# Second norm's rows as half precision pairs, turned by a transposing transfer, with the router one step later

### What does this kernel compute?

```
x1 = x + tanh(g_xattn) * attention(layernorm(x), ctx)
xf = layernorm(x1)                       # second norm, 8192 rows of 256
logits = xf @ w_g.T                      # router, 8 experts
top_logits, top_idx = top_k(logits, 2)
probs = softmax(top_logits)
h = square(relu(buf @ c_fc))             # buf: rows of xf by expert, up to a capacity
out = x1 + tanh(g_ffn) * sum(probs * (h @ c_proj)[their places])
```

### What was edited?

The second norm's rows are kept as a half precision high part (ScalarE) and a low part (GpSimd, `low_x2`). One transposing transfer from SyncE turns both into `x2T`, which has two buffers now. TensorE takes three products (high by high, low by high, high by low) in half precision for each half of the features, one step later than the router stood before; the weights of the router are split once at the start and scaled by `WS`, and VectorE scales the logits back as it keeps them. TensorE's transposes `turn_x2` and ScalarE's copy out of PSUM are gone.

```diff
@@ -160,7 +160,9 @@
         mv2 = sa("mv2", [P, 2])
         rstd2 = sa("rstd2", [P, 1])
         xn2 = sa("xn2", [P, 2, D])
-        x2T = sa("x2T", [P, DC, P])
+        x2_hl = sa("x2_hl", [P, 2, 2, D], F16)
+        x2T = sa("x2T", [P, 2, 2 * DC, P], F16)
+        wg_hl = sa("wg_hl", [P, 2, DC, E], F16)
         var_e = sa("var_e", [P, GB])
         var_e2 = sa("var_e2", [P, 1])
         mhalf = sa("mhalf", [P, GB])
@@ -191,7 +193,9 @@
         pT_ps, pT_hi, pT_lo, rinv_done = sem("pT_ps"), sem("pT_hi"), sem("pT_lo"), sem("rinv_done")
         o_ps, o_done, oT_ps, oT_done = sem("o_ps"), sem("o_done"), sem("oT_ps"), sem("oT_done")
         y_ps, x1_done, st2_done, xn2_done = sem("y_ps"), sem("x1_done"), sem("st2_done"), sem("xn2_done")
-        x2T_ps, x2T_done, lg_ps, lg_done = sem("x2T_ps"), sem("x2T_done"), sem("lg_ps"), sem("lg_done")
+        x2_hi, x2_lo, lg_ps, lg_done = sem("x2_hi"), sem("x2_lo"), sem("lg_ps"), sem("lg_done")
+        x2T_in = [sem(f"x2T_in{i}") for i in range(2)]
+        wg_hi, wg_lo = sem("wg_hi"), sem("wg_lo")
         x1_out = [sem(f"x1_out{i}") for i in range(2)]
         xn2_out = [sem(f"xn2_out{i}") for i in range(2)]
         zero_out = sem("zero_out")
@@ -215,7 +219,7 @@
 
             return not isint(k) or (8 * k + r - lag >= 0 and 8 * k + r - lag < B)
 
-        LAGS = 3
+        LAGS = 4
 
         def schedule(eng, step):
 
@@ -325,6 +329,13 @@
                     if valid(k, r, -1):
                         n = (r + 1) % WR
                         sp.dma_start(wp_raw[:, n], piece_of(k, r + 1)[0]).then_inc(wp_in[n], 16)
+                if valid(k, r, 3):
+                    b = (r - 3) % 2
+                    sp.wait_ge(x2_hi, cnt(k, r - 3))
+                    sp.wait_ge(x2_lo, cnt(k, r - 3))
+                    if valid(k, r, 5):
+                        sp.wait_ge(lg_ps, cnt(k, r - 5))
+                    sp.dma_start_transpose(x2T[:, b], x2_hl[:, b].rearrange("p h d -> p (h d)")).then_inc(x2T_in[b], 16)
                 if valid(k, r, 2):
                     b = r % 2
                     row = (8 * k + r - 2) * S
@@ -343,6 +354,8 @@
 
             schedule(sp, step)
             for b in range(2):
+                sp.wait_ge(x2T_in[b], 16 * (B // 2))
+            for b in range(2):
                 sp.wait_ge(wp_out[b], 16 * (B // 2))
                 sp.wait_ge(x1_out[b], 16 * (B // 2))
                 sp.wait_ge(xn2_out[b], 16 * (B // 2))
@@ -418,7 +431,17 @@
             add_xb(0, 0)
             low_part(0, 4, 0)
 
+            def low_x2(k, r):
+
+                b = r % 2
+                pool.wait_ge(x2_hi, cnt(k, r))
+                if r >= 2:
+                    pool.wait_ge(x2T_in[b], 16 * (r // 2))
+                pool.tensor_tensor(x2_hl[:, b, 1], xn2[:, b], x2_hl[:, b, 0], ALU.subtract).then_inc(x2_lo, 1)
+
             def step(k, r):
+                if valid(k, r, 3):
+                    low_x2(k, r - 3)
                 for base in at(r, -1):
                     rstd_in(k, base)
                 if valid(k, r, 2):
@@ -511,8 +534,12 @@
                 act.wait_ge(shift2_done, cnt(k, r))
                 if not isint(k) or r >= 2:
                     act.wait_ge(xn2_out[b], 16 * (4 * k + r // 2))
-                    act.wait_ge(x2T_ps, cnt(k, r - 2))
+                    act.wait_ge(x2_lo, cnt(k, r - 2))
                 act.activation(xn2[:, b], x1[:, b], ACT.Identity, bias=shift2[:, 0:1], scale=rstd2[:, 0:1]).then_inc(xn2_done, 1)
+                act.wait_ge(xn2_done, cnt(k, r))
+                if r >= 2:
+                    act.wait_ge(x2T_in[b], 16 * (r // 2))
+                act.activation(x2_hl[:, b, 0], xn2[:, b], ACT.Copy).then_inc(x2_hi, 1)
 
             def high_piece(k, r):
 
@@ -537,6 +564,8 @@
             prep(0, 0, 3)
             norm_out(0, 4, range(GB))
             weights(0, 0)
+            act.wait_ge(wo_in, 32)
+            act.activation(wg_hl[:, 0], wg_sb[:, :, :], ACT.Copy, scale=WS).then_inc(wg_hi, 1)
             prep(0, 4, 0)
             weights(0, 1)
 
@@ -551,9 +580,6 @@
                         i = act.activation(oT[64 * half:64 * half + 64], ps_o[0:64, :].rearrange("p (q v s) -> p v q s", q=4, v=V4)[:, 2 * half:2 * half + 2],
                                            ACT.Copy)
                     i.then_inc(oT_done, 1)
-                if valid(k, r, 3):
-                    act.wait_ge(x2T_ps, cnt(k, r - 3))
-                    act.activation(x2T[:, :, :], ps_m[:, D:2 * D].rearrange("p (c n) -> p c n", c=DC), ACT.Copy).then_inc(x2T_done, 1)
                 if valid(k, r, 1):
                     high_piece(k, r - 1)
                 if not at(r, 3):
@@ -712,29 +738,26 @@
             def project_o(k, r):
                 pe.wait_ge(oT_done, cnt(k, r))
 
-                if not isint(k) or r >= 2:
-                    pe.wait_ge(x2T_done, cnt(k, r - 2))
                 if not isint(k) or r >= 1:
                     pe.wait_ge(x1_done, cnt(k, r - 1))
                 else:
                     pe.wait_ge(bias_sum, 1)
-                if not isint(k) or r >= 3:
-                    pe.wait_ge(lg_done, cnt(k, r - 3))
+                if r >= 4:
+                    pe.wait_ge(lg_done, cnt(k, r - 4))
                 for v in range(2):
                     i = pe.matmul(ps_m[:, 0:D], oT[:, v].rearrange("p q s -> p (q s)"), wo_sb[:, v], start=(v == 0), stop=(v == 1))
                 i.then_inc(y_ps, 1)
 
-            def turn_x2(k, r):
+            def route(k, r):
+                pe.wait_ge(x2T_in[r % 2], 16 * (r // 2 + 1))
+                if r >= 1:
+                    pe.wait_ge(lg_done, cnt(k, r - 1))
+                else:
+                    pe.wait_ge(wg_lo, 1)
                 for c in range(DC):
-                    i = pe.transpose(ps_m[:, D + c * P:D + (c + 1) * P], xn2[:, r % 2, c * P:(c + 1) * P], ident)
-                i.then_inc(x2T_ps, 1)
-
-            def route(k, r):
-                pe.wait_ge(x2T_done, cnt(k, r))
-                if not isint(k) or r >= 1:
-                    pe.wait_ge(lg_done, cnt(k, r - 1))
-                for c in range(DC):
-                    i = pe.matmul(ps_m[:, D:D + E], x2T[:, c], wg_sb[:, c], start=(c == 0), stop=(c == DC - 1))
+                    for a, w in ((0, 0), (0, 1), (1, 0)):
+                        i = pe.matmul(ps_m[:, D:D + E], x2T[:, r % 2, a * DC + c], wg_hl[:, w, c], start=(c == 0 and a == 0 and w == 0),
+                                      stop=(c == DC - 1 and a == 1))
                 i.then_inc(lg_ps, 1)
 
             def step(k, r):
@@ -748,14 +771,6 @@
                     turn_p(k, r)
                 if valid(k, r, 1):
                     turn_o(k, r - 1)
-                if valid(k, r, 3):
-                    pe.wait_ge(xn2_done, cnt(k, r - 3))
-
-                    if valid(k, r, 2):
-                        pe.wait_ge(x1_done, cnt(k, r - 2))
-                    if not isint(k) or r >= 4:
-                        pe.wait_ge(lg_done, cnt(k, r - 4))
-                    turn_x2(k, r - 3)
                 if valid(k, r, -2):
                     scores(k, r + 2)
                 parts = [(base, part) for part in (3, 2, 1, 0) for base in at(r, part)]
@@ -765,8 +780,8 @@
                     heads_out(k, r)
                 if valid(k, r, 1):
                     project_o(k, r - 1)
-                if valid(k, r, 3):
-                    route(k, r - 3)
+                if valid(k, r, 4):
+                    route(k, r - 4)
                 for base, part in parts[1:]:
                     prep(k, base, part)
                 if valid(k, r, -3):
@@ -912,8 +927,8 @@
                     dve.wait_ge(init_pool, 3)
                 dve.wait_ge(y_ps, cnt(k, r))
 
-                if not isint(k) or r >= 2:
-                    dve.wait_ge(lg_ps, cnt(k, r - 2))
+                if r >= 3:
+                    dve.wait_ge(lg_ps, cnt(k, r - 3))
                 dve.wait_ge(xb_done, gcnt(k, r))
                 if not isint(k) or r >= 2:
                     dve.wait_ge(x1_out[b], 16 * (4 * k + r // 2))
@@ -931,7 +946,7 @@
 
             def keep_logits(k, r):
                 dve.wait_ge(lg_ps, cnt(k, r))
-                dve.tensor_copy(logits[:, bass.ds(8 * k + r, 1)].rearrange("p a e -> p (a e)"), ps_m[:, D:D + E]).then_inc(lg_done, 1)
+                dve.tensor_scalar(logits[:, r], ps_m[:, D:D + E], 1.0 / WS, None, ALU.mult).then_inc(lg_done, 1)
 
             def step(k, r):
 
@@ -952,8 +967,8 @@
                     take_o(k, r)
                 if valid(k, r, 1):
                     residual(k, r - 1)
-                if valid(k, r, 3):
-                    keep_logits(k, r - 3)
+                if valid(k, r, 4):
+                    keep_logits(k, r - 4)
                 if valid(k, r, 1):
                     stats2(k, r - 1)
                 for base in at(r, -3):
@@ -974,6 +989,8 @@
 
             soft(0, 0)
             add_bias()
+            dve.wait_ge(wg_hi, 1)
```

(1 more changed line is left out.)

### Where does the old version spend its time?

How to read it: one execution, slowest core, us unless ns; L and a number is a source line. 1 busy time by engine, 2 the same in 40 slices (tenths; PEclk the granted TensorE clock), 3 DMA queues, 4 the chain that set the end, 5 groups by cost and what they waited for, 6 DMA issues and landing times.

```text
span 1453.2 us, 43956 instructions
## 1 busy us (share of the span) xinstructions
PE 1317.9 (91%) x15550; PEld 1081.8 (74%) x15551; DVE 1034.0 (71%) x2252; ACT 919.0 (63%) x1686; POOL 730.5 (50%) x744
## 2 busy tenths in 40 slices
PE   4789999999999998467999999999999999999996
PEld 2566766777767677321788888888888888888885
DVE  5678888888888889698556566566666565656663
ACT  3577777777777776467455565655555555556563
POOL 5455555555555554201356555555555555655553
PEclk9899999999999999755899999999999999999998
DMA  5336555555555545591345444444454444444442
GB/s 180 86 91 164 147 152 152 154 157 147 151 147 150 143 118 147 176 337 56 64 76 83 73 82 75 83 75 83 73 81 78 78 79 75 83 75 81 74 83 37
DMA packets 311458, 161.59 MB, mean 111 GB/s; under 512 B 229504, under 2 KB 290080, under 8 KB 310240
## 3 DMA queue, kind: packets, MB, share of 16 engines
q1 hardware_dynamic: 284000, 120.47, 32.5%
q0 software_dynamic: 27264, 38.41, 16.2%
HBM read 72.28 MB, written 53.23 MB: 86 GB/s over the span
## 4 chain that ended last, share of the span: by engine, by line
PE 51%; DMA 0%; issue 0%; POOL 0%; SPq 0%; ACT 0%; DVE 0%; POOLq 0%
PE pe_h L1365 26%; PE pe_y L1379 26%; DMA rows_in<-xn_rows,idx_st 0%; DMA xe_T<-xe_hl 0%; POOL out_rows L1293 0%; SPq L1263 0%; DVE xe_hl L1421 0%; ACT xe_hl L1316 0%; ACT y_sb L1327 0%; POOL rows_in L1283 0%; DVE idx_st L1409 0%; POOLq L1292 0%; SPq L1259 0%
## 5 line engine op out<-in xcount | busy, mean ns | idle before, releaser
L1365 PE MATMUL pe_h<-xe_T,we_sb 128*128 128x256 f16 x3408 | 420.4, 274 | 13.6 <-DMA xe_T<-xe_hl 13.4
L1379 PE MATMUL pe_y<-we_sb,h_hl 128*128 x3408 | 418.1, 273 | 0.0
L1427 DVE TENSOR_TENSOR sq_sb<-r_sb 128x512 f32<-128x512 f32 x284 | 195.9, 690 | 278.8 <-ACT r_sb L1337 278.8
L1365 PEld LDWEIGHTS pe_h<-xe_T,we_sb 128*128 x3408 | 334.1, 98 | 54.6 <-issue 15.0
L1379 PEld LDWEIGHTS pe_y<-we_sb,h_hl 128*128 128x128 f16 x3408 | 333.5, 98 | 38.6
L1283 POOL DMA_INDIRECT rows_in<-xn_rows,idx_st x142 | 161.1, 1134 | 366.4 <-DVE idx_st L1409 335.3
L1337 ACT ACTIVATE r_sb<-pe_h 128x512 f32<-128x512 f32 x284 | 167.6, 590 | 186.7 <-PE pe_h L1365 186.7
L1293 POOL DMA_INDIRECT out_rows<-y_sb,idx_st x142 | 251.4, 1771 | 57.6 <-issue 42.4
L1430 DVE TENSOR_TENSOR h_hl<-sq_sb,h_hl 128x512 f16<-128x512 f32 x284 | 196.5, 692 | 11.6 <-DVE sq_sb L1427 0.6
L1341 ACT ACTIVATE h_hl<-r_sb 128x512 f16<-128x512 f32 x284 | 179.1, 630 | 9.0
L1327 ACT ACTIVATE y_sb<-pe_y,p_st 128x256 f32<-128x256 f32 x142 | 67.1, 474 | 120.4 <-PE pe_y L1379 111.8
(11 more groups left out here) (160 smaller groups left out, 1873.1 us busy)
## 6 DMA issues: line engine op xcount, KB each, us to landing
wp_raw<-in_w SPq DMA_DIRECT2D x64, 256.0 KB, 4.6
w_split<-wp_s SPq DMA_DIRECT2D x64, 256.0 KB, 4.1
we_sb<-w_split SPq DMA_DIRECT2D x8, 2048.0 KB, 14.9
xg<-in_x SPq DMA_DIRECT2D x16, 512.0 KB, 5.0
cg<-in_ctxT SPq DMA_DIRECT2D x16, 512.0 KB, 5.3
qd<-q_hl SPq DMA_DIRECT2D x128, 64.0 KB, 3.6
out_rows<-x SPq DMA_DIRECT2D x64, 128.0 KB, 4.1
xn_rows<-xn SPq DMA_DIRECT2D x64, 128.0 KB, 1.8
```

What stands on the lines that cost most here:

```text
L1365: i = pe.matmul(ps_h[:, c % 2, half * MT:(half + 1) * MT], weights(v, w, ci * F + f * P, P), xT[:, b, a, ci], start=(ci == 0 and w == 0 an ...
L1379: i = pe.matmul(ps_y[:, b, s, 0:D], h_hl[:, c % HR, a, half * MT + s * P:half * MT + (s + 1) * P], weights(v, w, at, D), start=(c == 0 and ...
L1427: dve.tensor_tensor(sq_sb[:, c % 2], r_sb[:, c % 2], r_sb[:, c % 2], ALU.mult).then_inc(sq_done, 1)
```

### How long did it take before?

| what | before |
|---|---|
| median of 3 runs | 1455.1 us (1452.18 to 1457.31) |
| profiled execution | 1455.0 us, span 1453.2 us |
| PE (TensorE matmul) busy | 1317.9 us, 91% |
| PEld (TensorE weight load) busy | 1081.8 us, 74% |
| DVE (VectorE) busy | 1034.0 us, 71% |
| ACT (ScalarE) busy | 919.0 us, 63% |
| POOL (GpSimd) busy | 730.5 us, 50% |
| of 300 to 400 us: PE, DVE, ACT, POOL busy | 90.53, 88.14, 78.33, 55.48 us |
| of 300 to 400 us: granted TensorE clock, DMA share | 1.00, 0.60 |

### Faster or slower?

The kernel now needs 0.7% more time.

The changed kernel takes 1464.59 us (median of 7 runs, 1459.66 to 1468.05) where the kernel before takes 1454.98 us beside it: slower by 9.6 us, ratio 1.007 with a 95% interval of 1.0056 to 1.0083. Its profiled execution took 1467.48 us, span 1465.7 us, so it lies 3 us above its median; its granted clock over the whole span, 0.940, stands at the low end of the seven (0.940 to 0.949).

A forecast was written before the change was run, and what follows sets the result against it. In the attention stage no engine bounds alone: VectorE runs nearly gapless in two steps of four, waiting for ScalarE or TensorE in the others. 1455 - 6.4 + 7.5 + 3 = about 1459 us, taken as 1458, range 1448 to 1468 us.

The forecast's parts named there:

- The copy delays VectorE: Attention stage, one step in four: ScalarE's new copy stands ahead of the copy VectorE waits for; 0.5 us x 15 = 7.5 us lost.
- The removed transposes gain 6.4 us: Attention stage: TensorE's transposes count only in the step that waits for TensorE; 0.4 us x 16 groups = 6.4 us gained.
- ScalarE's removed copy gives little: Attention stage: ScalarE's PSUM copy, 0.38 us, stood ahead of a wait for VectorE, so removing it gives little.
- The router even: Router on TensorE: six half precision matmuls of 8 columns replace four, each loading a weight tile; even, near 0.5 us.
- The end of the stage, 3 us: Last rows of the attention stage: copy, subtraction, transfer and router have nothing to hide behind; about 3 us more.
- GpSimd and the transfer have a step of slack: Attention stage: GpSimd's subtraction, about 0.6 us, and the transfer, 1.27 us to issue, have a step of slack.

### Why was the prediction right, and where its steps missed?

The forecast was 1458 us, in a range of 1448 to 1468 us, with slower as the likeliest of the three ways. The kernel took 1464.6 us, slower by 9.6 us, and the cost that the forecast held for the largest lay where it saw it. The loss was about three times the 3 us forecast, because one cost was missing from the sum and a gain in it was too large. The direction does not hang on the missing cost: with TensorE's idle time filled, so that its clock stayed up, the kernel was still slower by 5.5 us.

The main cause is the half precision copy of the second norm's rows on ScalarE. In one step of four the copy stands ahead of the four tiles of the next norm, and these ahead of the copy that VectorE waits for; TensorE waits with it, and its clock falls. With this copy made on GpSimd, and all else as changed, the kernel took 1458.3 us instead of 1464.6. The attention stage has 11 regular groups of four steps in its middle; in the profiled executions they took 379.7 us instead of 390.7 (381.8 before), and the clock fell in 1 of them instead of 9. With the copy alone added to the kernel before, that one took 1462.3 us instead of 1454.9.

- **The copy delays VectorE: right.** The forecast took 0.5 us in one step of four, 7.5 us over 15 groups. Added alone to the kernel before, the copy lengthened that step from 8.91 to 9.37 us, 0.46 us, and VectorE's wait over 11 groups from 21.8 to 26.9 us: 5.1 us in 11 groups, which makes 6.9 us in 15 (an estimate, 0.46 us each).
- **The clock: the term that was missing.** No step of the forecast asked what TensorE does while it waits. After the change it was busy 0.85 and 1.20 us of two windows of 2 us in that step, and near the end of the second the granted clock fell to 0.50, 1.2 GHz, in which the output projection took 2.07 us instead of 1.13. The Trainium skill, on the page "TensorE: Matmul & The Clock Gate", section "HAM oscillation — how this bites in real kernels", describes a kernel in which waits for transfers between bursts of matmuls let the clock fall again and again. The trace agrees that the fall recurs, in 9 of 11 groups and in none before; but here TensorE waits for VectorE and ScalarE, 0.80 to 1.15 us at a time, which is shorter than the waits there. With eight unused matmuls in the idle time no group showed a fall, the 11 groups took 384.3 us instead of 390.7, so 6.4 us of the profiled execution, and the kernel 1460.4 us instead of 1464.6, so 4.2 us in the medians.
- **The removed transposes gain 6.4 us: the mis-sized term.** The forecast took TensorE's 0.40 us busy time as what the step in which VectorE waits for TensorE gains. The matmuls overlap: the scores began 0.75 us behind the turning of the heads' outputs before and 0.54 us after, as the lines below show, and that step went from 8.41 to 8.19 us, 0.22 us shorter. That is some 2.4 us in 11 groups and, as an estimate, 3.5 us in 16. With two transposes put back the step was at 8.41 us again. The same transposes had also kept TensorE busier: with them back, the clock fell in 3 groups of 11 instead of 9.
- **ScalarE's removed copy gives little: right.** With the two transposes put back and that copy still gone, the four steps of a group took 8.73, 9.37, 8.41 and 8.65 us, none clearly shorter than before (8.73, 8.91, 8.41 and 8.65).
- **The router even: right for the path.** Its matmuls were busy 0.30 us a step instead of 0.51, and two steps of each group kept their length, 8.73 and 8.65 us.
- **The end of the stage, 3 us: right in kind.** From the last step to the last logits it took 17.0 us instead of 15.3, so 1.7 us; the chain is copy, subtraction, transfer, router, with the router's wait at 2.69 us.
- **GpSimd and the transfer have a step of slack: half right.** Without the 64 transfers the 11 groups still took 388.3 us and the step with the norm tiles 9.36 us or more, so the transfers are not what stretches it. But with copy, subtraction and transfer later, the transfer by 6.5 us in the median, the router waited for it and the kernel took 1514.6 us: the slack was less than a step.

The sum of the 11 groups then closes: 5.1 us for the copy, less 2.4 us for the transposes, and 6.4 us for the clock make 9.1 us, where 8.9 us were measured. As the 6.4 us are themselves the difference of two measured times, what this checks is the rest: 381.8 + 5.1 - 2.4 = 384.5 us, where 384.3 us were measured with the idle time filled. The medians close in the same way, as an estimate: 6.9 us for the copy, less 3.5 us for the transposes, 4.2 us for the clock and 1.7 us for the end make 9.3 of the 9.6 us. Without the clock these terms make 5.1 us, where the forecast had 4.1; that the two are so near is in part luck, as the gain was forecast 2.9 us too large and the two costs together 1.9 us too large.

How copy and transposes work together on the clock shows in the time that TensorE waits for the four norm tiles. The wait and the falls are from the profiled executions; the last column is the granted clock over the whole span in all runs of a kernel.

| kernel | TensorE's wait, us (about) | groups of 11 with a fall | granted clock of all runs |
|---|---|---|---|
| before | 0.30 | 0 | 0.953 to 0.960 |
| changed, copy on GpSimd (transposes gone) | 0.70 | 1 | 0.948 to 0.954 |
| before, copy added on ScalarE | 0.75 | 3 | 0.952 to 0.956 |
| changed, two transposes put back | 0.94 | 3 | 0.950 to 0.955 |
| changed | 1.15 | 9 | 0.940 to 0.949 |
| changed, transfers left out | 1.15 | 7 | 0.940 to 0.946 |
| changed, idle time filled | 0.23 | 0 | 0.953 to 0.956 |

Copy or missing transposes alone make the clock fall seldom; both together make it fall in most groups.

The timeline of TensorE in the step in which VectorE waits for it, before:

```profile
318.81 0.60 PE L685 MATMUL ps_o<-cst,osb 128*64 128x128 f32 x4
...
319.56 1.29 PE L667 MATMUL ps_s<-kT,qd 64*128 64x48 f16 x48
```

and after the change:

```profile
323.82 0.60 PE L711 MATMUL ps_o<-cst,osb 128*64 128x128 f32 x4
324.36 1.29 PE L693 MATMUL ps_s<-kT,qd 64*128 64x48 f16 x48
```

The timeline of the last rows after the change (ScalarE's copy, GpSimd's subtraction, SyncE's transfer, the router):

```profile
614.42 0.42 ACT L542 ACTIVATE x_hl<-xn 128x256 f16<-128x256 f32 x1
...
614.91 0.67 POOL L440 TENSOR_TENSOR x_hl<-xn,x_hl 128x256 f16<-128x256 f32 x1 [1.16 <-ACT x_hl L542]
...
615.64 1.22 SPq L338 DMA_TRANSPOSE x2T<-x_hl x1
...
618.13 0.32 PE L759 MATMUL ps_m<-wg_hl,x2T 128*128 128x8 f16 x6 [2.69 <-DMA x2T<-x_hl]
```

Open: how much of the 9.6 us of the medians is the clock. Filling the gap gave 4.2 us in the medians and 6.4 us in the groups of the profiled executions; the profiled one of the changed kernel had a granted clock of 0.940, at the low end of its seven runs (0.940 to 0.949), so the 6.4 us are likely more than the clock usually costs. The run with transposes put back, 1464.2 us, did not separate the two in time, as what the clock gives back, 4.2 us, and what the transposes cost, 3.5 us, nearly balance (estimates). With the copy on GpSimd the kernel was still 3.4 us slower than before: in its profiled execution the groups were 2.0 us shorter, but the 11 steps behind them 1.2 us and the end 3.0 us longer.

### What carries over to other kernels?

Work that moves to an engine with idle time is priced at the place in its order where it is put: look for the step in which something that another engine waits for stands behind it, and price that step alone. Work taken from TensorE gains only what its neighbours in the pipeline then start earlier, and where TensorE waits on others already, look at the granted clock of that stretch: less work on it and a slightly longer wait can cost more than both are worth.

### What did the hardware show that I had not expected?

One wait of TensorE that grew from 0.30 to 1.15 us, by the 0.46 us of the copy and by the transposes gone ahead of it, was enough for the granted clock to go to 0.50 in 9 of 11 groups, though no single idle gap of TensorE in these groups was longer than 1.2 us (0.97 us before). Eight matmuls, 0.99 us, whose results nobody reads took the falls away when they stood in that gap. The granted clock was at one of two levels: windows of 1 us inside a fall read 0.50 and the others 1.00, with values between only where it changed. That there are two levels, 1.2 and 2.4 GHz, is what the Trainium skill says on the page "TensorE: Matmul & The Clock Gate", section "What's actually happening"; the trace agrees.
